# Linear attention read with the values stationary, its result with features on partitions

**Profile.** How to read it: one execution, slowest core, us unless ns; L and a number is a source line. 1 busy time by engine, 2 the same in 40 slices (tenths; PEclk the granted TensorE clock), 3 DMA queues, 4 the chain that set the end, 5 groups by cost and what they waited for, 6 DMA issues and landing times. The chain is left out here.

```text
span 1894.1 us, 29243 instructions
## 1 busy us (share of the span) xinstructions
PE 1621.0 (86%) x10784; PEld 1349.0 (71%) x10784; DVE 1141.9 (60%) x2429; ACT 637.9 (34%) x1024; POOL 623.7 (33%) x458
## 2 busy tenths in 40 slices
PE   3668998998998998988998977199989999999995
PEld 2356686686686776776875856188888888888884
DVE  3555366466466375465574553278777777777773
ACT  3223213212222231231132110055545555555552
POOL 2010013013013023022121130455666655665664
PEclk8769989989999999899899879599999999999998
DMA  9932352443444344244334346389999999999995
GB/s 362 347 126 90 117 198 90 146 167 112 136 155 140 107 155 156 91 156 155 129 142 156 122 161 244 114 236 275 252 258 254 259 266 264 268 258 265 262 259 80
DMA packets 89229, 356.48 MB, mean 188 GB/s; under 512 B 14224, under 2 KB 15648, under 8 KB 68000
## 3 DMA queue, kind: packets, MB, share of 16 engines
q1 hardware_dynamic: 56352, 287.88, 44.1%
q0 software_dynamic: 32768, 67.26, 16.2%
HBM read 294.54 MB, written 60.56 MB: 187 GB/s over the span
## 5 line engine op out<-in xcount | busy, mean ns | idle before, releaser
L543 POOL DMA_INDIRECT out<-e_y,table x128 | 237.2, 1853 | 217.1 <-issue 186.9
L336 PE MATMUL bank<-e_xt_hi,e_gu_hi 128*128 128x256 f32 x1024 | 294.9, 288 | 1.6 <-DVE e_xt_lo L1325 1.6
L482 POOL TENSOR_TENSOR rstd<-var_e,const 128x2 f32<-128x2 f32 (+1 forms) x40 | 66.1, 1658 | 698.0 <-DVE var_e L1182 445.7
L337 PE MATMUL bank<-e_xt_lo,e_gu_hi 128*128 128x256 f32 x1024 | 290.3, 283 | 0.0
L338 PE MATMUL bank<-e_xt_hi,e_gu_lo 128*128 128x256 f32 x1024 | 290.3, 283 | 0.0
L336 PE MATMUL bank<-normed_hi,cring 128*128 128x256 f32 x704 | 217.5, 309 | 34.4 <-DVE normed_lo L1216 21.5
L337 PE MATMUL bank<-normed_lo,cring 128*128 128x256 f32 x704 | 209.3, 297 | 0.0
L338 PE MATMUL bank<-normed_hi,cring 128*128 128x256 f32 x704 | 208.8, 297 | 0.0
L336 PEld LDWEIGHTS bank<-e_xt_hi,e_gu_hi 128*128 128x128 f32 x1024 | 196.6, 192 | 1.8 <-issue 1.8
L337 PEld LDWEIGHTS bank<-e_xt_lo,e_gu_hi 128*128 128x128 f32 x1024 | 197.0, 192 | 0.0
L338 PEld LDWEIGHTS bank<-e_xt_hi,e_gu_lo 128*128 128x128 f32 x1024 | 196.9, 192 | 0.0
(11 more groups left out here) (188 smaller groups left out, 3277.1 us busy)
## 6 DMA issues: line engine op xcount, KB each, us to landing
cring<-cw_split SPq DMA_DIRECT2D x88, 1024.0 KB, 5.2
e_w<-in_ew SPq DMA_DIRECT2D x64, 1024.0 KB, 5.8
cring<-cw_split SPq DMA_DIRECT2D x88, 512.0 KB, 5.0
e_w<-in_ew SPq DMA_DIRECT2D x64, 512.0 KB, 5.9
cw_split<-cring SPq DMA_DIRECT2D x11, 1536.0 KB, 6.0
cw_raw<-in_cw SPq DMA_DIRECT2D x11, 768.0 KB, 8.4
out<-resid SPq DMA_DIRECT2D x9, 512.0 KB, 3.0
weights<-in_gw SPq DMA_DIRECT2D x1, 4128.0 KB, 21.1
```

The source lines that it names most:

```text
L336: eng.matmul(out_, w_hi, m_hi, start=start, stop=False)
L337: eng.matmul(out_, w_hi, m_lo, start=False, stop=False)
L482: eng.tensor_tensor(dst, src, c["neg_half"][:, 0:n], ALU.pow).then_inc(done, 1)
L543: eng.indirect_dma_start(out, bass.IndirectOffsetOnAxis(ap=table[:, e * HALVES + h, 0:1].bitcast(u32), axis=0), e_y[e % 2][:, h, :], None, ...
```

**Old kernel.**

| | before |
|---|---|
| time, median of 3 runs | 1900.05 us (1895.84 to 1908.57) |
| profiled execution, its own time | 1895.88 us |
| its span, first to last instruction | 1894.1 us |
| TensorE busy | 1621.0 us (86%) |
| TensorE weight load busy | 1349.0 us (71%) |
| VectorE busy | 1141.9 us (60%) |
| ScalarE busy | 637.9 us (34%) |
| GpSimd busy | 623.7 us (33%) |
| mean granted clock of TensorE | 0.928 |

**Task.**

```python
xn = rmsnorm(x, ln1_w)
q, k, v, g = xn @ Wq, xn @ Wk * scaling, xn @ Wv, xn @ Wg + bg
gk = log_sigmoid(xn @ Wkg1 @ Wkg2 + bkg2) / NORMALIZER
def step(S, inp):                       # over the 32 rows, for each head
    qt, kt, vt, gt = inp
    S = S * exp(gt)[..., None] + kt[..., None] * vt[..., None, :]
    return S, einsum('bhk,bhkd->bhd', qt, S)
Sf, o = scan(step, S0, (qh, kh, vh, gh))
mu, var = mean(o, axis=-1), var(o, axis=-1)     # over the 32 features of a head
o = (o - mu) * rsqrt(var + 1e-05)
o = silu(g) * o
x = x + o @ Wo
xn2 = rmsnorm(x, ln2_w)
x = x + silu(xn2 @ W1) * (xn2 @ W3) @ W2
```

**Patch.** b_read now has the values of a head (128 by 32) stationary and the pair matrix (128 by 128) moving, so that the result has features on partitions and tokens on columns, four heads on four groups of 32 partitions. The head means are subtracted once from the columns of Wv (after ln1 is folded in), so that o comes out with mean zero. The sum of squares of a head comes from a product of the squares with "quad", the 0/1 matrix [128, 4] that says which head a feature belongs to. rstd is spread by ScalarE over the features of its head and turned by TensorE. The gate is computed with features on partitions, its bias added by ScalarE. The stage b_gated is gone, b_spread is new, and b_turn_out turns the spread rstd in place of the result.

```diff
-           "o0", "o1", "nT0", "nT1", "wo0", "wo1"]
+           "o0", "o1", "vr0", "vr1", "rb0", "rb1", "wo0", "wo1"]
...
-            "b_read1", "b_variance0", "b_variance1", "c7", "b_gated0", "b_gated1", "c8", "cy7", "c9", "cy8",
-            "next_norm", "c10", "b_turn_out0", "cy9", "b_turn_out1", "cy10", "c_norm", "b_out", "c_turn",
+            "b_read1", "b_variance0", "b_variance1", "c7", "c8", "cy7", "b_spread0", "c9",
+            "cy8", "b_spread1", "next_norm", "c10", "b_turn_out0", "cy9", "b_turn_out1", "cy10", "c_norm", "b_out", "c_turn",
...
                     eng.activation(grow, gate_z[:, :], ACT.Exp, scale=1.0 / NORMALIZER)
                     eng.activation(shrink, gate_z[:, :], ACT.Exp, scale=-1.0 / NORMALIZER).then_inc(decays, 1)
-                    for t in range(TILES):
-                        wait_evacuated(eng, f"gg{t}", g)
-                        eng.activation(temp[:, t, :], silu_g[:, t, :], ACT.Tanh, scale=0.5).then_inc(g_tanhed, 1)
+                    for n in range(2):
+                        wait_full(eng, f"gg{n}", g)
+                        for m in range(2):
+                            k = 2 * n + m
+                            last = eng.activation(gate_in[:, k, :], bank(f"gg{n}")[:, m * GT:(m + 1) * GT], ACT.Identity,
+                                                  bias=bg[:, k:k + 1])
+                            if m == 0:
+                                last.then_inc(g_biased, 1)
+                        freed(last, f"gg{n}")
+                    for n in range(2):
+                        eng.wait_ge(g_biased, g * 2 + n + 1)
+                        wait_evacuated(eng, f"gg{n}", g)
+                        eng.activation(temp[:, n, :], gate_in[:, 2 * n:2 * n + 2, :].rearrange("p a t -> p (a t)"), ACT.Tanh,
+                                       scale=0.5).then_inc(g_tanhed, 1)
                 elif name[:-1] == "b_read":
                     t = int(name[-1])
-                    eng.wait_ge(o_centered, g * TILES + t + 1)
-                    eng.activation(temp[:, t, :], o_sb[:, t, :], ACT.Square).then_inc(o_squared, 1)
-                elif name[:-1] == "b_turn_out":
-                    t = int(name[-1])
-                    turn_back(f"nT{t}", o_t, t, g)
+                    wait_full(eng, f"o{t}", g)
+                    eng.activation(square[:, t, :], bank(f"o{t}")[:, :], ACT.Square).then_inc(o_squared, 1)
+                elif name[:-1] == "b_spread":
+                    t = int(name[-1])
+                    eng.wait_ge(rstd_ready, g * 5 + 3 + t)
+                    eng.activation(spread[:, t, :].rearrange("p (h d) -> p h d", d=HD),
+                                   rstd[:, t, :].unsqueeze(2).to_broadcast([P, H, HD]), ACT.Copy).then_inc(rstd_spread, 1)
...
                 elif name == "b_silu":
-                    for t in range(TILES):
-                        rows(f"gg{t}", normed_t, t, wg_g, g)
+                    for n in range(2):
+                        columns(f"gg{n}", wg_g, normed_t, 2 * n, g)
...
                     for h in range(H):
                         n, r, par = h // 8, h % 8 // 2, h % 2
-                        last = eng.matmul(bank(f"o{t}")[:, h * HD:(h + 1) * HD], pair_t[:, t, 4 * r + 2 * n + par, :],
-                                          v_sb[:, t, h * HD:(h + 1) * HD], start=True, stop=True)
+                        a, hg = h % 4, h // 4
+                        last = eng.matmul(bank(f"o{t}")[32 * a:32 * a + 32, hg * P:(hg + 1) * P], v_sb[:, t, h * HD:(h + 1) * HD],
+                                          pair_t[:, t, 4 * r + 2 * n + par, :], start=True, stop=True)
                     full(last, f"o{t}")
+                elif name[:-1] == "b_variance":
+                    t = int(name[-1])
+                    eng.wait_ge(o_squared, g * TILES + t + 1)
+                    wait_bank_free(eng, f"vr{t}", g)
+                    for hg in range(HG):
+                        last = eng.matmul(bank(f"vr{t}")[:, 4 * hg:4 * hg + 4], square[:, t, hg * P:(hg + 1) * P], c["quad"],
+                                          start=True, stop=True)
+                    full(last, f"vr{t}")
                 elif name[:-1] == "b_turn_out":
                     t = int(name[-1])
-                    eng.wait_ge(o_ready, g * TILES + t + 1)
-                    turn(f"nT{t}", o_sb, t, g)
+                    eng.wait_ge(rstd_spread, g * TILES + t + 1)
+                    wait_bank_free(eng, f"rb{t}", g)
+                    for hg in range(HG):
+                        last = eng.transpose(bank(f"rb{t}")[:, hg * P:(hg + 1) * P], spread[:, t, hg * P:(hg + 1) * P], c["ident"])
+                    full(last, f"rb{t}")
...
-                        wait_evacuated(eng, f"nT{t}", g)
+                        wait_evacuated(eng, f"rb{t}", g)
                         rows(f"wo{t}", o_t, t, wo_g, g)
...
                     for w in (wq_g, wk_g, wv_g, wg_g, wkg1):
                         for k in range(KD):
                             eng.tensor_scalar(w[:, k, :], w[:, k, :], ln1[:, k:k + 1], None, ALU.mult).then_inc(folded, 1)
+
+                    center = Chain(eng, w_centering, 0)
+                    eng.wait_ge(folded, 5 * KD)
+                    for k in range(KD):
+                        center.link(eng.tensor_reduce(head_mean[:, :], heads(wv_g[:, k, :]), AX.X, ALU.add))
+                        center.link(eng.tensor_scalar(head_mean[:, :], head_mean[:, :], 1.0 / HD, None, ALU.mult))
+                        center.link(eng.tensor_tensor(heads(wv_g[:, k, :]), heads(wv_g[:, k, :]), per_head(head_mean[:, :]),
+                                                      ALU.subtract))
...
                 elif name == "b_silu":
                     ch = chain("ab", g)
-                    for t in range(TILES):
-                        wait_full(eng, f"gg{t}", g)
-                        freed(eng.tensor_tensor(silu_g[:, t, :], bank(f"gg{t}")[:, :], bg_b[:, :], ALU.add), f"gg{t}")
-                    for t in range(TILES):
-                        eng.wait_ge(g_tanhed, g * TILES + t + 1)
-
-                        ch.add(eng.scalar_tensor_tensor(silu_g[:, t, :], temp[:, t, :], 1.0, silu_g[:, t, :], ALU.add, ALU.mult))
+                    for n in range(2):
+                        eng.wait_ge(g_tanhed, g * 2 + n + 1)
+
+                        ch.add(eng.scalar_tensor_tensor(silu_g[:, 2 * n:2 * n + 2, :].rearrange("p a t -> p (a t)"), temp[:, n, :], 1.0,
+                                                        gate_in[:, 2 * n:2 * n + 2, :].rearrange("p a t -> p (a t)"),
...
                                                 c["causal_mul"].unsqueeze(1).to_broadcast([P, 4, P]), ALU.mult), f"A{t}{r}")
                 elif name[:-1] == "b_read":
                     t = int(name[-1])
-                    ch = chain("ab", g)
-                    wait_full(eng, f"o{t}", g)
-                    o = heads(bank(f"o{t}")[:, :])
-                    ch.link(eng.tensor_reduce(head_mean[:, t, :], o, AX.X, ALU.add))
-                    ch.link(eng.tensor_scalar(head_mean[:, t, :], head_mean[:, t, :], 1.0 / HD, None, ALU.mult))
-                    freed(eng.tensor_tensor(heads(o_sb[:, t, :]), o, per_head(head_mean[:, t, :]), ALU.subtract), f"o{t}")
+                    eng.wait_ge(o_squared, g * TILES + t + 1)
+
+                    freed(eng.scalar_tensor_tensor(o_sb[:, t, :].rearrange("p (k t) -> p k t", k=KD),
+                                                   bank(f"o{t}")[:, :].rearrange("p (k t) -> p k t", k=KD), 0.5,
+                                                   silu_g[:, :, t * P:(t + 1) * P], ALU.mult, ALU.mult), f"o{t}")
+                elif name[:-1] == "b_variance":
+                    t = int(name[-1])
+                    wait_full(eng, f"vr{t}", g)
+                    freed(eng.tensor_scalar(var_e[:, t, :], bank(f"vr{t}")[:, 0:H], 1.0 / HD, EPS, ALU.mult, ALU.add), f"vr{t}")
+                    wait_evacuated(eng, f"vr{t}", g)
+                    eng.tensor_scalar(spare[:, 0:1], mv[:, 0, 0:1], 1.0, None, ALU.mult).then_inc(var_ready, 1)
+                elif name[:-1] == "b_turn_out":
+                    t = int(name[-1])
+                    wait_full(eng, f"rb{t}", g)
                     wait_evacuated(eng, f"o{t}", g)
-
-                    eng.tensor_scalar(spare[:, 0:1], mv[:, 0, 0:1], 1.0, None, ALU.mult).then_inc(o_centered, 1)
-                elif name[:-1] == "b_variance":
-                    t = int(name[-1])
-                    ch = chain("ab", g)
-                    eng.wait_ge(o_squared, g * TILES + t + 1)
-                    ch.link(eng.tensor_reduce(row_sum[:, t, :], heads(temp[:, t, :]), AX.X, ALU.add))
-                    eng.tensor_scalar(var_e[:, t, :], row_sum[:, t, :], 1.0 / HD, EPS,
-                                      ALU.mult, ALU.add).then_inc(var_ready, 1)
-                elif name[:-1] == "b_gated":
-                    t = int(name[-1])
-                    ch = chain("ab", g)
```

(65 more changed lines are left out.)

**Effect.** New time over old: 0.9674, so faster.

| | before | after |
|---|---|---|
| time, median | 1900.51 us | 1839.39 us (1835.51 to 1843.17, 4 runs) |
| ratio to before, 95% interval | | 0.9674 (0.9631 to 0.9717) |
| profiled execution, its own time | 1895.88 us | 1835.67 us |
| its span | 1894.1 us | 1833.9 us |
| TensorE busy | 1621.0 us | 1567.0 us |

The change makes the kernel 3.3% faster, 61 us. The forecast was 1860 us, so it had the direction and two thirds of the size.

A forecast was written before the change was run, and what follows sets the result against it. TensorE was taken to bound the groups: 7.8 + 1 + 0.5 - 2.5 - 1.3 = 5.5 us saved a group, 44 us in eight, less about 6 us once, net 38 to 40 us. Forecast 1860 us, range 1838 to 1884.

The forecast's parts named there:

- VectorE's relief: Passes and a multiply dropped per tile ahead of the MLP's elementwise work, giving TensorE perhaps 0.5 us a group.
- TensorE sets the end: While the groups run, TensorE is busy nearly without a gap; a change is worth what its stream loses or gains.
- The saving: In each group's read, 10.1 us of old products become 2.3 us in the first attention's form, 7.8 us less.
- The variance products: After the read, 8 added products in two passes, 16 records, cost TensorE 2 us a group, say 2.5 at half clock.
- The clock: Half speed during the old read; without it some of what follows gets faster, about 1 us a group.
- The wait for the square: Between read and variance, TensorE waits for the second tile's square, an estimated 1.3 us a group.
- The gate and the turning: The gate's computation and the turning in each group were to cost TensorE the same as before.
- Centring Wv: Once, in the first group, VectorE takes about 6 us to centre Wv's columns, and TensorE waits for it.

**Why the prediction held, and where it was short.**

The forecast was 1860 us and the kernel took 1839.39 us, 61 us less than before where 40 were forecast. The main cause of the outcome is the form of the read on TensorE: 64 records of 32 columns streamed against 128 stationary ones, which took 9.75 us in the mean of the middle groups, became 64 records of 128 columns streamed against 32 stationary ones, which take 2.0 us. With the new read alone, put into the kernel before, the time was 1835.45 us (ratio 0.9656), as with the full change (1839.39 us, 0.9674); with the old read put back into the changed kernel it was 1929.94 us, 90.5 us more than the full change. With as many passes put on VectorE in the changed kernel as it had lost (busy 1141.5 us, before 1141.9 us) it was 1846.27 us, so VectorE's relief is worth some 7 us at most. The rest of the change, the mean folded into Wv, the variance by products and the turned rstd, costs about what it brings, as the first of these runs shows.

- **TensorE sets the end, and the read's records are what counts: right.** The prediction took the cost of the new form from the first attention, which has the same shapes, 2.3 us a group for the same number of records. It measured 2.0 us. The old read was put at 10.1 us, the busy time of its records in five groups; from its start to the next product it took 9.75 us in the mean of the second to the sixth group, and 10.35 us in the fifth. The saving was 7.7 us in the mean, as forecast (7.8 us), and 8.3 us in the fifth group.
- **Why the form is so much cheaper.** The old products each loaded a stationary matrix of 128 columns to stream 32; at full clock their records follow each other at 109 ns (the first tile's 32 records, two to a head, take 3.5 us). The new ones load 32 columns and stream 128, four heads to four column groups, and follow at 2.01 us / 64 = 31 ns. The variance products, with 4 columns streaming against 128 stationary ones, take 1.81 us / 16 = 113 ns: between 4 and 32 streamed columns the pace does not change. The Trainium skill, page "TensorE: Matmul & The Clock Gate", section "LDWEIGHTS (loading the stationary operand)", says that a load takes its columns divided by 1.2 in ns, an estimate of 107 and 27 ns here; the trace agrees at full clock, with 109 to 113 and 31 ns, while at half clock the old records follow at 213 ns. The count of stationary columns is not the whole account, though. The products of the scores (normed, q_t) hold 128 columns too, on 32 partitions and in four groups of partitions in turn, and 32 of their records take 1.1 us from the first start to the next product's, 35 ns each (changed kernel, fifth group):

```profile
615.78 1.17 PE L909 MATMUL bank<-normed,q_t 32*128 32x128 f32 x32
616.89 0.39 PE L339 MATMUL bank<-normed_hi,cring 128*128 128x256 f32 x1
```

How much of the new read's pace is the load of 32 columns and how much the four groups in turn is not separated by any run. The Trainium skill, page "TensorEngine Tiling (Array Packing)", section "When to Use Tiling", advises this very swap with fourfold column tiling where 32 columns stream; 7.7 us a group is what it gave here.
- **The clock: the mechanism was seen, its share was not.** The prediction counted 1 us a group for the clock in what follows the read and 0.5 us for VectorE. From the end of the old read to the Wo product 22.54 us became 20.46 us, the variance products taken out (means of the second to the sixth group), 2.1 us less against 1.5. With the new read alone it became 21.27 us, so that 1.3 of the 2.1 us come with the read and 0.8 us with the rest of the change. But the clock was also inside the read's own term: in the fifth group the first tile's read took 3.5 us at full clock, the second 6.8 us at half. At full clock both take 7.0 us, as measured with the two old reads set apart by one MLP stage. So of the mean of 9.75 us about 2.7 us is half clock and 5.0 us the dearer form, and with the 1.3 us behind the read the clock gives about 4 us a group, an estimate from these stretches. Having the old read at full clock is worth nothing by itself, though: the kernel with the reads set apart took 1918.31 us, 15 us more than the kernel before, since half clock turned up elsewhere in the groups and TensorE's waits for VectorE's h_lo went from 35.0 to 62.2 us.
- **The wait for the square: wrong.** The prediction had TensorE wait 1.3 us a group between read and variance for the square of the second tile; the trace shows no wait there. With two tiles in turn, the square of one lies under TensorE's work on the other: read, read, variance, variance. The step that failed is to have counted the second square's whole latency, when the first tile's four products of the variance stood in front of it.
- **The variance products: 1.8 us a group, not 2.5 us.** The prediction added for half clock, and in all groups but the first the clock stayed at full. With the old read put back in front of them they took 3.4 us a group, so the fear was sound for that order. The gate and the turning cost TensorE the same as before, as forecast.
- These terms carry it for a middle group: 5.5 forecast, 0.1 less from the read, and 1.3 more from the wait, 0.7 from the variance products, 0.6 from what follows the read, make 8.0 us, as measured in the mean from read to Wo product. About 1 us of it is given back in the rest of the group, where short stretches of half clock now fall (what brings them there is open); read to read the middle groups gain 7.1 us.
- **The ends.** Centring Wv took VectorE 6.6 us, about as forecast (6 us), but the first read began only 3.8 us later. In the first group both kernels stand at half clock around the read, where the old read takes 13.6 us and the new one 3.8 us, and the group gained 11.2 us instead of 5.5. Both were to the good, and neither was foreseen.
- **VectorE's relief: rightly small.** It was put at 0.5 us a group, 4 us. Putting the load back cost 7 us, with intervals that overlap; from read to Wo product it cost 0.4 us in a middle group (24.6 against 24.3 us), and over the whole of the middle groups nothing (647.0 against 648.0 us).

The error of 21 us thus has no single source: about 1.6 us in each of the five middle groups (7.1 against 5.5), 5.7 us in the first group, 2.2 us at the start, and about 2 us in each of the last three stretches, of which the experts' 1.5 us is within what that stretch varies from kernel to kernel. The largest term within a group is the wait that did not occur.

**What to carry to other kernels.**

Where a float32 product streams 32 columns against 128 stationary ones, swapping the two, with four products on four groups of columns, can pay: 64 records went from 9.75 us in the mean to 2.0 us. Take the price of the new form from a stage that has it already. Before pricing anything near a stage at half clock, split that stage's own duration by the clock: what is saved may be half clock, and what follows it is cheaper too. A wait on another engine between two tiles worked in turn is to be priced only by what is left of it after the other tile's work.

**What the runs showed of the hardware.**

- The half clock can fall on an engine that the record shows busy throughout: under the old read TensorE was busy 5.00 of 5.00 us at clock 0.50. The new read, also a full stretch, kept 1.00.
- Setting the products apart changed where the clock fell. With 64 records of the old read in a row the clock fell 3.4 to 4.7 us after its start and stayed at half for 10.2 us, in each of the second to the eighth group. With 32 records, then 24 MLP products, then 32 more, it fell behind the first 32 in five of these seven groups, for 3.4 us and onto the MLP's products, behind the second 32 in one, and in two groups at neither.
- Records of a product with 128 stationary columns on all 128 partitions follow at 109 to 113 ns at full clock, with 32 or 4 columns streamed, and at 213 ns at half; those with 128 stationary columns on 32 partitions, in four groups of partitions in turn, at 35 ns.
- With the old read and the variance products one behind the other the half clock lasted 13.7 us a group instead of 10.2. The same variance products cost 28.4 us behind the old read and 17.2 us behind the new one.
